# A graph layer on one core: the score column turned by VectorE and copied by GpSimd instead of transposed by TensorE

## The chip, the core and the metric

The kernel runs on one core of a Trainium2 chip. The metric is device time in microseconds. In the text and the profile PE is TensorE, DVE is VectorE, ACT is ScalarE, POOL is GpSimd and SP is SyncE.

## The reference

Sixteen graphs of 512 nodes with 256 features, all in float32. For each graph, with X its nodes and A its adjacency:

```python
Xw = X @ Wv + bv
sj = Xw @ aw[:d, 0]
si = Xw @ aw[d:, 0]
e = leaky_relu(sj[:, None, :] + si[:, :, None] + ab[0], negative_slope=0.2)
alpha = A * exp(e)
transition = alpha / (sum(alpha, axis=-1) + 1e-12)
for k in range(3):
    H = H + Xk @ Wk[k] + bk[k]
    Xk = transition @ Xk
out = layernorm(X + relu(H))
```

## The kernel before

A graph's 512 nodes are four blocks of 128, and its products are in three families, each with operands split in a high and a low part (three matmuls for one product):

- products_a (lines 292 to 304): the node features times Wk[1] and Wk[2], 512 columns, block b into PSUM bank b % 2 of ps_a. A block has 6 matmuls. ACT empties the bank (leave_a, line 457), and DVE takes the low part from it (g2_low, line 627); block 2 waits for g2_low of block 0, whose bank it takes.
- products_b (line 306), "the small product": features times Wk[0] and the two score vectors, 258 columns, 6 matmuls a block, into the one bank ps_b. DVE adds the bias and moves it to g0s (leave_b, line 618). Columns SJ and SI of g0s hold the two scores of each node, one node a partition.
- apply_1 and apply_2 (lines 336 and 359): the transposed transition matrix times the features, 12 matmuls of 256 or 258 columns a block, into ps_u.

The matrix alpha is made from the scores: ACT computes exp(-0.8 * si + sj) for each of four blocks (exponential, line 474), with si along the free dimension and the same in all partitions, sj one number a partition; DVE takes the maximum with a factor and multiplies by the adjacency (times_adj, line 632); ACT and DVE split it (alpha_high, alpha_low). The row of si is what the change is about. Before, PE makes it (spread_si, line 326): four transposes of the column, broadcast to 128 columns, into the bank ps_z:

```python
for b in range(NB):
    end = nc.tensor.transpose(ps_z[:, b * P:(b + 1) * P],
                              g0s[u][:, b, SI:SI + 1].to_broadcast([P, P]), ident[:, :])
end.then_inc(z_done, 4)
```

The order of each engine's work is written out by hand; semaphores tie the engines. The loop has 14 steps (seven passes with two halves). A step with number g4 finishes graph g4 (apply_2, hidden, residual, then mean and norm on POOL and deviation and normalise on ACT), is in the middle of the next graph (products_a, apply_1), and prepares the one after (products_b, the row of si, the exponentials, the first half of times_adj, split of x). Graph numbers count in fours. PE's order within a step: products_a blocks 1 and 2, products_b 0, products_a 3, apply_2 0, 1, 2, products_b 1, apply_2 3, products_b 2, apply_1 0, products_b 3, apply_1 1, the transposes, apply_1 2, products_a 0 of the graph after, apply_1 3.

ACT's order at a step's end: factor, split of x, four exponentials, two deviations of the graph being finished; the next step begins with leave_a(0). DVE's: leave_b(3), residual(3), split of x, times_adj(0), row_sums(0), invert(0), combine(0); the next step begins with g2_low(0).

## Time and profile before

| | |
|---|---|
| median of 3 runs | 346.98 us (346.96 to 347.08) |
| profiled execution | 347.81 us |
| its span, first to last instruction | 346.0 us |
| mean granted clock of PE | 0.996 |
| PE busy | 336.0 us, 97% of the span |
| DVE busy | 255.8 us, 74% |
| ACT busy | 215.4 us, 62% |
| POOL busy | 48.4 us, 14% |

The span is what the trace covers; the execution's time has 1.8 us more around it. Busy time counts instructions that compute; matmuls are pipelined, so that the length of one in the timeline (0.28 us) is more than the distance to the next (0.12 us). Timelines are in us from the span's start.

### The profile page before, as it was taken

To read this page: it belongs to the slowest core of one execution; us is meant where nothing else is said; L and a number is where in the kernel's file an instruction comes from. 1 tells how busy PE (TensorE), PEld (TensorE's weight loads), DVE (VectorE), ACT (ScalarE), POOL (GpSimd) and SP (SyncE) were. 2 spreads that over 40 slices of the span, in tenths; PEclk is the share of its full clock that TensorE was granted. 3 is DMA by queue.
4 is the path that set the end of the run, shared out by engine and by line. 5 is a ranking of instruction groups with operands and counts; after the bars stand their busy time and mean duration, and the time that the engine had idled before them with its cause. 6 is when DMAs were issued, how large, how long until landed. Compare 5 with 4: busy or idle time off the path is not lost.

```text
span 346.0 us, 7220 instructions
## 1 busy us (share of the span) xinstructions
PE 336.0 (97%) x2400; PEld 316.9 (92%) x2400; DVE 255.8 (74%) x603; ACT 215.4 (62%) x484; POOL 48.4 (14%) x139
## 2 busy tenths in 40 slices
PE   7999999999999999999999999999999999999991
PEld 6899999989999998999999899999989999898990
DVE  1586878687787868778786887778788777876863
ACT  3476267465875646677564766756576674657655
POOL 1202010111110011111011111101111100111232
PEclk9999999999999999999999999999999999999998
DMA  7614602507052150704316070340706134012013
GB/s 262 284 48 196 243 3 95 210 0 304 0 213 91 62 241 0 303 0 179 124 30 273 0 294 9 138 165 16 287 0 258 45 114 190 0 61 63 16 48 123
DMA packets 10885, 43.15 MB, mean 125 GB/s; under 512 B 1269, under 2 KB 2552, under 8 KB 8824
## 3 DMA queue, kind: packets, MB, share of 16 engines
q1 hardware_dynamic: 8168, 35.13, 26.6%
q10 hardware_dynamic: 2704, 7.87, 5.8%
q8 instruction: 5, 0.08, 0.1%
q14 instruction: 8, 0.07, 0.1%
HBM read 34.61 MB, written 8.39 MB: 124 GB/s over the span
## 4 chain that ended last, share of the span: by engine, by line
PE 95%; DMA 2%; DVE 1%; ACT 1%; POOL 1%; issue 0%; ACTq 0%; POOLq 0%; DVEq 0%
PE ps_u L350 9%; PE ps_u L354 9%; PE ps_u L352 9%; PE ps_a L302 9%; PE ps_a L300 9%; PE ps_a L301 9%; PE ps_u L367 9%; PE ps_u L366 9%; PE ps_u L365 9%; PE ps_b L322 4%; PE ps_b L321 4%; PE ps_b L320 4%; PE ps_z L332 2%; DMA xT_in<-xT_dram 2%; PE ps_u L320 1%; PE ps_u L321 1%
## 5 line engine op out<-in xcount | busy, mean ns | idle before, releaser
L350 PE MATMUL ps_u<-g_hi,al_hi 128*128 128x258 f32 x256 | 73.7, 288 | 0.0
L354 PE MATMUL ps_u<-g_hi,al_lo 128*128 128x258 f32 x256 | 72.2, 282 | 0.0
L352 PE MATMUL ps_u<-g_lo,al_hi 128*128 128x256 f32 x256 | 72.0, 281 | 0.0
L367 PE MATMUL ps_u<-v_hi,al_lo 128*128 128x256 f32 x252 | 71.1, 282 | 0.0
L365 PE MATMUL ps_u<-v_hi,al_hi 128*128 128x256 f32 x252 | 71.0, 282 | 0.0
L366 PE MATMUL ps_u<-v_lo,al_hi 128*128 128x256 f32 x252 | 70.7, 281 | 0.0
L300 PE MATMUL ps_a<-w_hi,xT_hi 128*128 128x512 f32 x128 | 50.8, 397 | 0.0
L302 PE MATMUL ps_a<-w_hi,xT_lo 128*128 128x512 f32 x128 | 50.7, 396 | 0.0
L301 PE MATMUL ps_a<-w_lo,xT_hi 128*128 128x512 f32 x128 | 50.7, 396 | 0.0
L639 DVE SCALAR_TENSOR_TENSOR alpha<-alpha,factors,adj_in 128x512 f32<-128x512 f32 x64 | 45.3, 749 | 7.0 <-ACT alpha L480 6.3
L352 PEld LDWEIGHTS ps_u<-g_lo,al_hi 128*128 128x128 f32 x256 | 48.6, 190 | 0.7
L350 PEld LDWEIGHTS ps_u<-g_hi,al_hi 128*128 128x128 f32 x256 | 48.3, 189 | 0.7
L463 ACT ACTIVATE g_hi<-ps_a 128x256 fp32r<-128x256 f32 x64 | 24.8, 387 | 38.4 <-PE ps_a L302 38.4
L366 PEld LDWEIGHTS ps_u<-v_lo,al_hi 128*128 128x128 f32 x252 | 47.8, 190 | 0.7
L354 PEld LDWEIGHTS ps_u<-g_hi,al_lo 128*128 128x128 f32 x256 | 48.4, 189 | 0.0
L365 PEld LDWEIGHTS ps_u<-v_hi,al_hi 128*128 128x128 f32 x252 | 47.4, 188 | 0.7
L367 PEld LDWEIGHTS ps_u<-v_hi,al_lo 128*128 128x128 f32 x252 | 47.2, 187 | 0.0
L624 DVE TENSOR_TENSOR g0s<-ps_b,bias_row 128x258 f32<-128x258 f32 x56 | 23.8, 424 | 24.4 <-PE ps_b L322 23.0
L512 ACT ACTIVATE res<-y,shift,rstd 128x256 f32<-128x256 f32 x63 | 34.4, 595 | 11.0 <-POOL shift L275 11.0
L480 ACT ACTIVATE alpha<-ps_z,g0s 128x512 f32<-128x512 f32 x64 | 39.0, 689 | 3.6 <-PE ps_z L332 2.4
L471 ACT ACTIVATE factors<-g0s 128x8 f32<-128x8 f32 x16 | 3.4, 211 | 59.3 <-DVE g0s L624 52.0
L645 DVE TENSOR_TENSOR al_lo<-alpha,al_hi 128x1024 fp32r<-128x1024 f32 x32 | 38.9, 1216 | 0.2
(78 smaller groups left out, 657.5 us busy)
## 6 DMA issues: line engine op xcount, KB each, us to landing
adj_in<-adjT_dram SPq DMA_DIRECT2D x16, 1024.0 KB, 4.8
x_in<-x_dram SPq DMA_DIRECT2D x16, 512.0 KB, 5.5
xT_in<-xT_dram SPq DMA_DIRECT2D x15, 512.0 KB, 6.2
out_dram<-res ACTq DMA_DIRECT2D x14, 512.0 KB, 2.8
w_raw<-Wk_dram SPq DMA_DIRECT2D x3, 256.0 KB, 4.7
xT_in<-xT_dram ACTq DMA_DIRECT2D x2, 256.0 KB, 5.6
out_dram<-res SPq DMA_DIRECT2D x1, 512.0 KB, 3.1
out_dram<-res SPq DMA_DIRECT2D x2, 256.0 KB, 2.0
```

What stands on the lines that cost most here:

```text
L300: nc.tensor.matmul(bank, xT_hi[u][:, k, rows], w_hi[:, k, 0:WA], start=k == 0, stop=False)
L301: nc.tensor.matmul(bank, xT_hi[u][:, k, rows], w_lo[:, k, 0:WA], start=False, stop=False)
L302: end = nc.tensor.matmul(bank, xT_lo[u][:, k, rows], w_hi[:, k, 0:WA], start=False, stop=k == KB - 1)
L350: nc.tensor.matmul(ps_u[:, b, 0:U1], al_hi[u][:, j, cols], g2_hi[u][:, j, :], start=j == 0, stop=False)
L352: nc.tensor.matmul(ps_u[:, b, 0:D], al_hi[u][:, j, cols], g2_lo[u][:, j, :], start=False, stop=False)
L354: end = nc.tensor.matmul(ps_u[:, b, 0:U1], al_lo[u][:, j, cols], g2_hi[u][:, j, :], start=False, stop=j == NB - 1)
L365: nc.tensor.matmul(bank, al_hi[u][:, j, cols], v_hi[u][:, j, :], start=j == 0, stop=False)
L366: nc.tensor.matmul(bank, al_hi[u][:, j, cols], v_lo[u][:, j, :], start=False, stop=False)
L367: end = nc.tensor.matmul(bank, al_lo[u][:, j, cols], v_hi[u][:, j, :], start=False, stop=j == NB - 1)
L480: nc.scalar.activation(alpha[:, b, :], ps_z[:, :], ACT.Exp, scale=-0.8, bias=g0s[u][:, b, SJ:SJ + 1])\
L639: nc.vector.scalar_tensor_tensor(alpha[:, b, :], alpha[:, b, :], factors[u][:, b, 0:1], adj_in[u][:, b, :], ALU.max, ALU.mult).then_inc(al ...
L645: nc.vector.tensor_tensor(al_lo[u][:, rows, :], alpha[:, rows, :], al_hi[u][:, rows, :].bitcast(F32), ALU.subtract).then_inc(al_ready, 2)
```

## The change

- In the loop the transposes of spread_si are gone; only the first two graphs, ahead of the loop, still use them (spread_early_si, into bank 0 of ps_b, as ps_z is gone).
- DVE turns the column, as broadcast to 32 columns, in squares of 32 x 32 (turn_si): each partition of a quadrant of 32 then holds the 32 scores of that quadrant, for four blocks (128 numbers).
- POOL copies these from quadrant to quadrant (spread_si): eight copies of 32 partitions x 128 numbers and two of 64 partitions x 256, each waiting for the one before. They stand at the start of POOL's round, ahead of the means.
- The exponentials read the result si_wide in SBUF and not ps_z in PSUM.
- ps_b has two banks; products_b has its blocks 1, 2 and 3 earlier in PE's order.
- On DVE leave_b(2) and (3) move forward with them, and the first half of times_adj goes behind combine(0).

```diff
@@ gpsimd
+            def spread_si(g4):
+                if not isinstance(g4, int) or g4 > 8:
+                    pool.wait_ge(norm_ready, done(g4, -8))
+                else:
+                    pool.wait_ge(x_split, 12)
+                pool.wait_ge(si_turned, done(g4, -4))
+                for q in range(P // SQUARE):
+                    for n, to in ((2 * q, q), (2 * q + 1, q ^ 1)):
+                        if n > 0:
+                            pool.wait_ge(si_copied, 10 * g4 + 4 * n - 80)
+                        nc.gpsimd.tensor_scalar(si_wide[to * SQUARE:(to + 1) * SQUARE, q, :, :],
+                                                si_turn[q * SQUARE:(q + 1) * SQUARE, :, :], 1.0, None, ALU.mult)\
+                            .then_inc(si_copied, 4)
+                for n, here, there in ((8, 0, 2), (9, 2, 0)):
+                    pool.wait_ge(si_copied, 10 * g4 + 4 * n - 80)
+                    nc.gpsimd.tensor_scalar(si_wide[there * SQUARE:(there + 2) * SQUARE, here:here + 2, :, :],
+                                            si_wide[here * SQUARE:(here + 2) * SQUARE, here:here + 2, :, :], 1.0,
+                                            None, ALU.mult).then_inc(si_copied, 4)
+                pool.wait_ge(si_copied, 10 * g4 - 40)
...
+            def both(g4, prepare=True):
+                if prepare:
+                    spread_si(g4 + 8)
                 mean(g4, 0)
@@ tensor
                 if not start:
-                    pe.wait_ge(g0s_ready, done(g4, b))
+                    pe.wait_ge(g0s_ready, done(g4, b - 1))
...
-                bank = ps_u[:, b, 0:WB] if start else ps_b[:, 0:WB]
+                bank = ps_u[:, b, 0:WB] if start else ps_b[:, b % 2, 0:WB]
...
                     apply_2(g4, u, 0)
+                    products_b(g4 + 8, u, 1)
                     apply_2(g4, u, 1)
                     apply_2(g4, u, 2)
-                    products_b(g4 + 8, u, 1)
+                    products_b(g4 + 8, u, 2)
                     apply_2(g4, u, 3)
-                    products_b(g4 + 8, u, 2)
+                    products_b(g4 + 8, u, 3)
                     apply_1(g4 + 4, 1 - u, 0)
-                    products_b(g4 + 8, u, 3)
                     apply_1(g4 + 4, 1 - u, 1)
-                    spread_si(g4 + 8, u)
                     apply_1(g4 + 4, 1 - u, 2)
@@ scalar
+                elif b == 0:
+                    act.wait_ge(si_copied, 10 * g4 - 40)
+                    act.wait_ge(al_ready, g4)
+                result, scores = alpha[:, b, :], ps_b[:, 0, :]
+                if not early:
+                    result = result.rearrange("p (b q f) -> p b q f", b=NB, f=SQUARE)
+                    scores = si_wide[:, :, :, :].rearrange("p q b f -> p b q f")
@@ vector
+            def turn_si(g4, u):
+                dve.wait_ge(g0s_ready, done(g4, 4))
+                dve.wait_ge(exp_done, g4)
+                nc.vector.transpose(si_turn[:, :, :], g0s[u][:, :, SI:SI + 1].to_broadcast([P, NB, SQUARE]))\
+                    .then_inc(si_turned, 4)
...
                 hidden(g4, u, 2)
+                if prepare:
+                    leave_b(g4 + 8, u, 2)
                 residual(g4, u, 0, x_loads)
                 hidden(g4, u, 3)
                 if prepare:
-                    leave_b(g4 + 8, u, 2)
+                    leave_b(g4 + 8, u, 3)
+                    turn_si(g4 + 8, u)
                 residual(g4, u, 1, x_loads)
                 residual(g4, u, 2, x_loads)
-                if prepare:
-                    leave_b(g4 + 8, u, 3)
                 residual(g4, u, 3, x_loads)
                 if split:
                     split_x(g4 + 12, 1 - u)
-                if prepare:
-                    times_adj(g4 + 8, u, 0, adj_loads)
                 row_sums(g4 + 4, 1 - u, 0)
                 invert(g4 + 4, 1 - u, 0)
                 combine(g4 + 4, 1 - u, 0)
+                if prepare:
+                    times_adj(g4 + 8, u, 0, adj_loads)
```

DVE, end of a step in the loop, before (h is hidden, g0s leave_b, y residual, xT_lo the split of x, alpha times_adj):

```order
L677 SCALAR_TENSOR_TENSOR h<-ps_u,rcp,g0s 128x256 [waits t2_done]
L620 REGISTER_ALU
L624 TENSOR_TENSOR g0s<-ps_b,bias_row 128x258 [waits h_done,wb_done]
L689 SCALAR_TENSOR_TENSOR y,y_sum<-h,x_in 128x256 [waits h_done] x2
L620 REGISTER_ALU
L624 TENSOR_TENSOR g0s<-ps_b,bias_row 128x258 [waits h_done,wb_done]
L689 SCALAR_TENSOR_TENSOR y,y_sum<-h,x_in 128x256 [waits h_done]
L614 REGISTER_ALU [waits x_split]
L615 TENSOR_TENSOR xT_lo<-xT_in,xT_hi 128x1024 [waits xh_ready]
L637 REGISTER_ALU [waits factors_done,exp_done]
L639 SCALAR_TENSOR_TENSOR alpha<-alpha,factors,adj_in 128x512 [waits adj_loaded0]
L639 SCALAR_TENSOR_TENSOR alpha<-alpha,factors,adj_in 128x512
```

The same place after the change:

```order
L720 SCALAR_TENSOR_TENSOR h<-ps_u,rcp,g0s 128x256 [waits t2_done]
L656 REGISTER_ALU
L660 TENSOR_TENSOR g0s<-ps_b,bias_row 128x258 [waits h_done,wb_done]
L667 STREAM_TRANSPOSE si_turn<-g0s 128x128 [waits exp_done,g0s_ready]
L732 SCALAR_TENSOR_TENSOR y,y_sum<-h,x_in 128x256 [waits h_done] x3
L650 REGISTER_ALU [waits x_split]
L651 TENSOR_TENSOR xT_lo<-xT_in,xT_hi 128x1024 [waits xh_ready]
L695 SCALAR_TENSOR_TENSOR denom<-factors,ps_u 128x2 [waits t1_done]
L701 RECIPROCAL rcp<-denom 128x2 [waits denom_done]
L707 SCALAR_TENSOR_TENSOR v<-ps_u,rcp,g_1 128x256 [waits rcp_done]
L707 SCALAR_TENSOR_TENSOR v<-ps_u,rcp,g_1 128x256
```

The last leave_b is now next to the one before, with the turn right behind it and ahead of three residuals, and alpha no longer stands between xT_lo and denom.

POOL, start of a round in the loop after the change (before, the round began with the two rows of minus_mean):

```order
L293 TENSOR_SCALAR si_wide<-si_turn 32x128 [waits si_copied]
L297 REGISTER_ALU
L298 TENSOR_SCALAR si_wide<-si_wide 64x256 [waits si_copied]
L297 REGISTER_ALU
L298 TENSOR_SCALAR si_wide<-si_wide 64x256 [waits si_copied]
L301 REGISTER_ALU
L259 REGISTER_ALU [waits si_copied]
L262 TENSOR_SCALAR minus_mean<-y_sum 128x2 [waits norm_ready,y_done]
L262 TENSOR_SCALAR minus_mean<-y_sum 128x2 [waits y_done]
```

Here stand the last three of the ten copies, each with its own wait for si_copied, and behind them the two means with which the round began before.

## Rows read from the trace of the kernel before

**Rows 1.** The page: busy shares, and engine shares of the chain that ended last
```profile
PE 336.0 (97%) x2400; PEld 316.9 (92%) x2400; DVE 255.8 (74%) x603; ACT 215.4 (62%) x484; POOL 48.4 (14%) x139
...
PE 95%; DMA 2%; DVE 1%; ACT 1%; POOL 1%; issue 0%; ACTq 0%; POOLq 0%; DVEq 0%
```

**Rows 2.** Chain that ended last, in order of time: start us, us, what (transposes)
```profile
148.76 0.44 PE ps_z L332 x4
...
169.18 0.44 PE ps_z L332 x4
```

**Rows 3.** Timeline of PE: start us, us, engine, line, operation, tiles, shapes, count
```profile
195.54 0.40 PE L300 MATMUL ps_a<-w_hi,xT_hi 128*128 128x512 f32 x1
...
206.25 0.28 PE L350 MATMUL ps_u<-g_hi,al_hi 128*128 128x258 f32 x1
...
207.69 0.29 PE L320 MATMUL ps_b<-w_hi,xT_hi 128*128 128x258 f32 x1
...
208.41 0.28 PE L350 MATMUL ps_u<-g_hi,al_hi 128*128 128x258 f32 x1
```

**Rows 4.** Timeline of DVE, 192 to 211 us (idle before it in brackets)
```profile
192.69 0.15 DVE L652 SCALAR_TENSOR_TENSOR denom<-factors,ps_u 128x2 f32<-128x2 f32 x1
192.94 0.17 DVE L658 RECIPROCAL rcp<-denom 128x2 f32<-128x2 f32 x1
...
194.04 0.42 DVE L629 TENSOR_TENSOR g_lo<-ps_a,g_hi 128x256 fp32r<-128x256 f32 x1
...
207.57 0.08 DVE L689 DVE_READ_ACCUMULATOR y<-h,x_in 128x1 f32 x1
...
208.61 0.43 DVE L624 TENSOR_TENSOR g0s<-ps_b,bias_row 128x258 f32<-128x258 f32 x1 [0.61 <-PE ps_b L322]
...
210.46 1.23 DVE L615 TENSOR_TENSOR xT_lo<-xT_in,xT_hi 128x1024 fp32r<-128x1024 f32 x1 [1.08 <-ACT xT_hi L455]
```

**Rows 5.** Timeline of ACT, 189.5 to 194 us
```profile
190.06 2.42 ACT L480 ACTIVATE alpha<-ps_z,g0s 128x512 f32<-128x512 f32 x4
...
193.34 0.39 ACT L463 ACTIVATE g_hi<-ps_a 128x256 fp32r<-128x256 f32 x1
```

**Rows 6.** Timeline of POOL, 193 to 211 us
```profile
193.62 0.19 POOL L266 TENSOR_SCALAR var_eps<-dev_sum 128x2 f32<-128x2 f32 x1 [4.29 <-ACT res L502]
193.98 0.71 POOL L271 TENSOR_TENSOR rstd<-var_eps,minus_half 128x2 f32<-128x2 f32 x1 [0.17 <-POOL var_eps L266]
...
207.81 0.26 POOL L258 TENSOR_SCALAR minus_mean<-y_sum 128x2 f32<-128x2 f32 x1 [3.46 <-DVE y L689]
```

**Rows 7.** Groups of POOL instructions: count | busy us, mean ns | idle before
```profile
L250 POOL TENSOR_TENSOR xT_lo<-xT_in,xT_hi 128x1024 fp32r<-128x1024 f32 x2 | 4.7, 2374 | 22.1 <-ACT xT_hi L455 22.1
L237 POOL TENSOR_SCALAR_AFFINE_SELECT ident<-ident 128x128 f32<-128x128 f32 x1 | 0.3, 292 | 0.1
...
L235 POOL MEMSET ones<- 128x128 f32 x1 | 0.2, 205 | 0.0
L241 POOL MEMSET g_hi<- 128x8 f32 x2 | 0.1, 106 | 0.0
```

**Rows 8.** Timeline of DVE and POOL, 323.9 to 325.3 us
```profile
323.97 1.22 DVE L645 TENSOR_TENSOR al_lo<-alpha,al_hi 128x1024 fp32r<-128x1024 f32 x1
...
324.49 0.75 POOL L266 TENSOR_SCALAR var_eps<-dev_sum 128x2 f32<-128x2 f32 x1 [6.96 <-ACT res L502]
```

**Rows 9.** Timeline of PE at the start and at the end
```profile
8.99 0.42 PE L321 MATMUL ps_u<-w_lo,xT_hi 128*128 128x258 f32 x1
9.21 0.42 PE L322 MATMUL ps_u<-w_hi,xT_lo 128*128 128x258 f32 x1
...
13.03 0.28 PE L321 MATMUL ps_u<-w_lo,xT_hi 128*128 128x258 f32 x1
...
338.02 0.28 PE L367 MATMUL ps_u<-v_hi,al_lo 128*128 128x256 f32 x1
```

**Rows 10.** Window: us, PE, PEld, DVE, ACT, POOL busy, PEclk, DMA share, GB/s
```profile
342.50:343.50 1.00, 0.00 (x0) 0.00 (x0) 0.41 (x1) 0.56 (x1) 0.24 (x2) 0.80 0.27 102
```

More of the change, by code:

```diff
@@ L284, in _ @@
             both(0)
-            with pool.Fori(4, 4 * G - 4, 4) as g4:
+            with pool.Fori(4, 4 * G - 8, 4) as g4:
                 both(g4)
+            both(4 * G - 8, prepare=False)
             norm(4 * G - 4, 0)
@@ L324, in products_b, with spread_early_si @@
                 end.then_inc(wb_done, 1)
-            def spread_si(g4, u):
+            def spread_early_si(g4, u):
                 pe.wait_ge(g0s_ready, done(g4, 4))
-                if not isinstance(g4, int) or g4 > 0:
+                if g4 > 0:
                     pe.wait_ge(exp_done, g4)
                 for b in range(NB):
-                    end = nc.tensor.transpose(ps_z[:, b * P:(b + 1) * P],
+                    end = nc.tensor.transpose(ps_b[:, 0, b * P:(b + 1) * P],
                                               g0s[u][:, b, SI:SI + 1].to_broadcast([P, P]), ident[:, :])
@@ L384, in _ @@
                 for e in range(KB):
-                    end = nc.tensor.matmul(ps_z[:, 2 * k:2 * k + 2], wvT[:, e, k * P:(k + 1) * P], a_bv_sb[:, e, 0:2],
+                    end = nc.tensor.matmul(ps_b[:, 1, 2 * k:2 * k + 2], wvT[:, e, k * P:(k + 1) * P], a_bv_sb[:, e, 0:2],
                                            start=e == 0, stop=e == KB - 1)
@@ L393, in _ @@
             pe.wait_ge(rows_loaded, 32)
-            nc.tensor.matmul(ps_b[:, 0:D + 2], ones[0:STEPS, :], bk_ab[:, :], start=True, stop=False)
+            nc.tensor.matmul(ps_b[:, 0, 0:D + 2], ones[0:STEPS, :], bk_ab[:, :], start=True, stop=False)
             for e in range(KB):
-                end = nc.tensor.matmul(ps_b[:, D:D + 2], a_bv_sb[:, e, 2:3].to_broadcast([P, P]), a_bv_sb[:, e, 0:2],
+                end = nc.tensor.matmul(ps_b[:, 0, D:D + 2], a_bv_sb[:, e, 2:3].to_broadcast([P, P]), a_bv_sb[:, e, 0:2],
                                        start=False, stop=e == KB - 1)
@@ L441, in _ @@
             pe.wait_ge(g0s_ready, 4 * G)
-            apply_2(LOOPED, 0, 3, bank=ps_b[:, 0:D])
+            apply_2(LOOPED, 0, 3, bank=ps_b[:, 0, 0:D])
             for sources in (ALL[:2], ALL[2:]):
@@ L474, in exponential @@
             def exponential(g4, u, b):
-                if b == 0:
+                early = isinstance(g4, int) and g4 < 8
+                if b == 0 and early:
                     act.wait_ge(z_done, done(g4, 4))
-                    if not isinstance(g4, int) or g4 > 0:
+                    if g4 > 0:
                         act.wait_ge(al_ready, g4)
-                nc.scalar.activation(alpha[:, b, :], ps_z[:, :], ACT.Exp, scale=-0.8, bias=g0s[u][:, b, SJ:SJ + 1])\
+                elif b == 0:
[5 more added lines that the diff above has]
+                    scores = si_wide[:, :, :, :].rearrange("p q b f -> p b q f")
+                nc.scalar.activation(result, scores, ACT.Exp, scale=-0.8, bias=g0s[u][:, b, SJ:SJ + 1])\
                     .then_inc(exp_done, 1)
@@ L622, in leave_b @@
                     dve.wait_ge(h_done, done(g4, b - 7))
-                bank = ps_u[:, b, 0:WB] if start else ps_b[:, 0:WB]
+                bank = ps_u[:, b, 0:WB] if start else ps_b[:, b % 2, 0:WB]
                 nc.vector.tensor_tensor(g0s[u][:, b, :], bank, bias_row[:, :], ALU.add)\
                     .then_inc(g0s_ready, 1)
+            def turn_si(g4, u):
[3 more added lines that the diff above has]
+                    .then_inc(si_turned, 4)
             def g2_low(g4, u, b):
@@ L695, in _ @@
                 nc.vector.tensor_scalar(w_raw[:, :, WA + D + a],
-                                        ps_z[:, 0:2 * KB].rearrange("p (k a) -> p k a", a=2)[:, :, a], scale, None,
+                                        ps_b[:, 1, 0:2 * KB].rearrange("p (k a) -> p k a", a=2)[:, :, a], scale, None,
                                         ALU.mult).then_inc(setup, 1)
@@ L814, in _ @@
             combine(LOOPED + 4, 1, 1)
-            hidden(LOOPED, 0, 3, bank=ps_b[:, 0:D])
+            hidden(LOOPED, 0, 3, bank=ps_b[:, 0, 0:D])
             residual(LOOPED, 0, 3, 8 * G)
```

16 lines of the change are left out of this document (10 added, 6 removed).

## The prediction

> **What bounds the kernel now.** I read the page first, then the chain of waits, then the timelines of one step on each engine. The page shows TensorE (PE) busy 97% of the span and owner of 95% of the chain that ended last [rows 1]; DVE, ACT and POOL have room. In the chain the four transposes of one step stand 20.42 us after those of the step before, and take 0.44 us of it each time [rows 2]. So a step of the loop lasts 20.42 us, all of it PE work: without transposes PE alone would need 20.42 - 0.44 = 19.98 us.
>
> What the busy shares don't show is the circle through the other engines. The third block of products_a in a step (call it pa2) needs the PSUM bank that leave_a(0) and g2_low(0) empty, and ACT comes to leave_a(0) late. Follow it in one step. The first exponential starts at 190.06, leave_a(0), behind the other three and two deviations, at 193.34 [rows 5]; g2_low(0) runs 194.04 to 194.46 on DVE [rows 4]; PE starts pa2 at 195.54 [rows 3]. From the first exponential to the release is thus **4.40 us**, and the release comes 1.08 us before PE wants it. That 1.08 us is all the room there is.
>
> **The change, part by part.** *Transposes out of the loop:* 14 of the 16 groups go (two stay ahead of the loop), 14 x 0.44 = 6.2 us off PE. This is the whole possible gain.
>
> *The small product moved forward:* same matmuls, other order. Its last block (b3) ran from 207.69 to 208.41, behind the first apply_1 block, which took 206.25 to 207.69 [rows 3]; now it stands ahead of it. By those rows pa2 to the end of b3 is the stretch 195.54 to 206.25 plus 0.72 = 11.43 us. leave_b(3) starts 0.20 us after the next matmul's start (208.41 to 208.61) [rows 3, 4]. Two banks take the waits on leave_b out of PE's way. None of this costs PE time. For DVE the order around it changes, with no work added but the turn; hidden(3) and alpha_low, laid out from the same rows, still end before their users want them.
>
> *times_adj(0) behind combine(0):* two DVE operations are moved, and they end well before leave_a(0), so I cost them at nothing; the cover is ACT's two last exponentials and deviations. On POOL the copies go in ahead of minus_mean, which the deviations on ACT wait for: it ends about 0.4 us behind the last copy, when ACT has its four exponentials still to do, so this too costs nothing.
>
> *The new path of the score column.* Write LT for the time from the start of leave_b(3) to the first exponential. It has five parts.
> 1. leave_b(3), 0.43 us; a dependent DVE operation starts 0.10 us after its producer's end (denom 192.69 + 0.15, reciprocal at 192.94) [rows 4]; the 128-column turn, for which no row exists: between 0.15 us for 2 columns and 0.42 for 256 [rows 4], I take 0.28; and 0.16 us from DVE's end to POOL's start (207.57 + 0.08, then 207.81) [rows 4, 6]. Together 0.97.
> 2. Ten POOL copies, each waiting for the one before. The cheapest pitch of two dependent POOL operations that the trace has is 193.62 to 193.98, 0.36 us for 2 columns: 0.19 of work and 0.17 of hand-over [rows 6]. Columns: the fills give (205 - 106) / 120 = 0.83 ns a column, and the one select that reads and writes 128 columns takes 0.29 [rows 7]. I take 0.31 for the eight copies of 128 columns and 0.40 for the two of 256, as nearest to that select. 8 x 0.48 + 0.57 + 0.40 = 4.81 us. Bounds: below, fills' prices (0.205 and 0.31), 3.79 us; above, the slope of the two-input subtract, (2374 - 190) / 1022 = 2.14 ns a column [rows 7], so 0.46 and 0.73, 6.67 us.
> 3. Contention. A POOL operation that meets a DVE operation with two SBUF inputs stands: var_eps took 0.75 us in place of 0.19 and ended at 325.24, 0.05 after alpha_low (323.97 + 1.22) [rows 8]; minus_mean beside a residual took 0.26 [rows 6]. The copies start as DVE does three residuals and then the split of x, 1.23 us [rows 4], all with two SBUF inputs. Laid out behind one another the third copy ends 3.14 us after leave_b(3)'s start and not 2.24: 0.90 us lost. Bounds: 0 if the copies get in first, up to 2.
> 4. 0.03 us to wake ACT, an estimate from how closely its starts follow POOL's ends.
>
> LT = 0.97 + 4.81 + 0.90 + 0.03 = **6.71 us**. In the step shown it was 1.9 (208.61 to 210.48, 20.42 behind 190.06), and x's split on ACT filled that time.
>
> The SBUF page of the Trainium skill (SBUF — State Buffer, "Who interferes with whom") says that such a DVE instruction and a reading GpSimd one exclude each other for the whole instruction, whichever starts first. By that rule the loss may fall on DVE instead: no loss here would make the sum below 12.6 us smaller.
>
> **The sum.** The circle is now: 0.20 (release to PE's next matmul, an estimate: a hand-over and a weight load) + 11.43 + 0.20 + LT + 4.40 = 16.23 + LT, with the exponentials costed as before although they read SBUF now. With LT = 6.71 a step takes **22.94 us**; PE stands for 22.94 - 19.98 = 2.96 of them, ahead of pa2. Against 20.42 that is 2.52 us more, 14 times: +35.3 us. The profiled execution took 347.81 us, so 383.1; the median of the runs is 346.98, 0.83 less, so **382** us.
>
> Break-even is LT = 4.19; the full gain needs LT of 3.75 or less. Even ten copies at the 2-column pitch and no contention give 1.00 + 9 x 0.36 + 0.19 = 4.43, a step of 20.66, and +3.4 us.
>
> The GpSimd page of the Trainium skill (GPSIMD Engine Reference, "Elementwise — side-by-side cycle accounting") gives 1.8 cycles an element as the best case of a tight loop, which is 1.5 ns at its 1.2 GHz. An estimate by that page: copies of 0.38 and 0.57 us, a chain of 5.71 us, and 12.6 us more than my sum, 395.
>
> **The rivals.**
> - *Copies win the port* (POOL first, DVE waits; the split of x has time). LT 5.81, step 22.04, +22.7: 370. For it: each copy is short and asks again at once. Against: the two rows above, in which DVE was first and POOL stood.
> - *The copies are slow*, near the two-input slope: LT 8.57, step 24.80, +61.3: 408. Against: one input only.
> - *PE's clock falls in the pause.* At the start, matmuls of 258 columns stood 0.22 us apart (8.99, 9.21) [rows 9] against 0.12 now (six in 0.72) [rows 3]: the two levels, 1.2 and 2.4 GHz. At the end, PE's last matmul ended at 338.30 and the granted clock fell within 342.5 to 343.5 [rows 9, 10], over 4 us later. The pause here is 3.0 us, shorter; if the clock did fall, the stretch of low pace would be that of the start, 8.99 to 13.03 [rows 9], 4.0 us, of which 1.8 are lost in each step: +25, 407. The TensorE page of the Trainium skill (TensorE: Matmul & The Clock Gate, Part 1) has an idle engine return to 1.2 GHz, the same risk.
> - *The chain hides* (other side). If a dependent copy costs under 0.32 us, hand-over included, LT falls under 4.19 and the kernel is faster; under 0.275 it is PE-bound again: 346.98 - 6.2 = 340.8. For it: 32 partitions instead of 128, and POOL's spans are rough. Against: 0.36 was measured with 2 columns, and these have 128 and 256.
>
> **How the numbers follow.** Forecast with its own spread 0.50, copies win 0.19, slow copies 0.08, clock 0.06, a little slower (the lower bounds) 0.04; faster 0.10; within 0.2% 0.03, since break-even is one point of a wide scale. 0.2%, 0.7 us, is about what a measurement of this kernel can tell. Range: low end by the fills' prices without contention, LT 4.79, step 21.02, +8.4: 355; high end the slow copies, 408. It leaves out the faster cases, no change, and part of slow copies and clock, under 0.2. Faster 0.10, same 0.03, slower 0.87.
>
> **What would show it.** A step of 22 to 24 us; one pause of PE per step, ahead of the third products_a block, released by DVE's g_lo; the first exponential waiting for POOL 6 to 7 us behind leave_b(3); ten copies 0.4 to 0.6 us apart, longer beside residuals and split; PE's chain share down, POOL's up by some 5 us a step. The prediction is wrong if copies stand under 0.32 us apart, if PE pauses elsewhere (ahead of apply_2 for v_lo, say), or if the granted clock drops within steps.

## The result, and the profile after

The change makes the kernel slower: 442.57 us (median of 4 runs, 442.28 to 443.06) against 347.03 (346.96 to 347.26) for the kernel before on the same chip. The ratio is 1.2747, with a 95% interval of 1.2714 to 1.2781; +95.5 us in place of the forecast +35. The profiled execution's span is 440.7 us, and its mean granted clock 0.886 in place of 0.996. The direction was forecast, the size was not: 442.57 lies above the range's upper end, 408.

From the page of the changed kernel: busy shares, the granted clock in 40 slices, the chain by engine, and three groups with what ended the idle time before them. They answer to [rows 1] and [rows 7].

```profile
PE 359.4 (82%) x2344; PEld 331.2 (75%) x2344; DVE 266.4 (60%) x617; ACT 215.7 (49%) x484; POOL 147.9 (34%) x279
...
PEclk9999979699796987969889698896988969889697
...
PE 45%; POOL 20%; ACT 10%; issue 7%; DVE 4%; POOLq 1%; ACTq 0%; DVEq 0%
...
L328 PE MATMUL ps_a<-w_hi,xT_hi 128*128 128x512 f32 x128 | 62.2, 486 | 71.3 <-DVE g_lo L672 71.3
...
L293 POOL TENSOR_SCALAR si_wide<-si_turn 32x128 f32<-32x128 f32 x112 | 67.6, 603 | 72.2 <-DVE si_turn L667 57.0
...
L516 ACT ACTIVATE alpha<-si_wide,g0s 128x512 f32<-128x512 f32 x56 | 35.8, 710 | 102.0 <-POOL si_wide L298 102.0
```

PE has fallen from 95% of the chain to 45%, and POOL, ACT and DVE have come in: the circle through the other engines decides. PE waits 71.3 us in 14 places, all ahead of products_a and all for DVE's g_lo; ACT waits 102.0 us for the last copy. And the clock row, which was at 9 throughout but for its last slice, now dips again and again. The 112 narrow copies take 603 ns each.

Two rows of the chain give the step. leave_b(3) of two steps in a row, from the chain that ended last (start us, us, what); they answer to the transposes of [rows 2]:

```profile
206.35 0.44 DVE g0s L660
...
233.65 0.44 DVE g0s L660
```

27.30 us a step here (27.29 over several) and not 20.42. Over 14 steps that is 96.2 us, all of the difference. Now once round the circle. DVE's timeline, then POOL's (start us, us, engine, line, operation [idle before <- releaser]):

```profile
206.35 0.43 DVE L660 TENSOR_TENSOR g0s<-ps_b,bias_row 128x258 f32<-128x258 f32 x1 [0.23 <-PE ps_b L350]
206.87 0.31 DVE L667 STREAM_TRANSPOSE si_turn<-g0s 128x128 f32<-128x128 f32 x1
...
208.20 1.29 DVE L651 TENSOR_TENSOR xT_lo<-xT_in,xT_hi 128x1024 fp32r<-128x1024 f32 x1
```

```profile
207.34 0.55 POOL L293 TENSOR_SCALAR si_wide<-si_turn 32x128 f32<-32x128 f32 x1 [3.10 <-DVE si_turn L667]
208.05 0.62 POOL L293 TENSOR_SCALAR si_wide<-si_turn 32x128 f32<-32x128 f32 x1 [0.16 <-POOL si_wide L293]
208.82 1.06 POOL L293 TENSOR_SCALAR si_wide<-si_turn 32x128 f32<-32x128 f32 x1 [0.15 <-POOL si_wide L293]
210.04 0.52 POOL L293 TENSOR_SCALAR si_wide<-si_turn 32x128 f32<-32x128 f32 x1 [0.16 <-POOL si_wide L293]
...
213.44 0.86 POOL L298 TENSOR_SCALAR si_wide<-si_wide 64x256 f32<-64x256 f32 x1 [0.15 <-POOL si_wide L293]
214.46 0.86 POOL L298 TENSOR_SCALAR si_wide<-si_wide 64x256 f32<-64x256 f32 x1 [0.15 <-POOL si_wide L298]
```

An undisturbed narrow copy takes 0.52 to 0.53 us, a wide one 0.86, a hand-over 0.15. The third copy takes 1.06: it began while DVE's split of x (208.20 to 209.49) ran, and ended at 209.88, 0.39 us behind it. The ten take 7.98 us, from 207.34 to 215.32. ACT's timeline, DVE's row of the release, and PE's timeline; they answer to [rows 5, 4, 3]:

```profile
215.34 2.56 ACT L516 ACTIVATE alpha<-si_wide,g0s 128x512 f32<-128x512 f32 x4 [7.24 <-POOL si_wide L298]
...
218.79 0.36 ACT L491 ACTIVATE g_hi<-ps_a 128x256 fp32r<-128x256 f32 x1
```

```profile
219.45 0.42 DVE L672 TENSOR_TENSOR g_lo<-ps_a,g_hi 128x256 fp32r<-128x256 f32 x1 [1.24 <-ACT g L492]
```

```profile
214.44 0.40 PE L330 MATMUL ps_a<-w_hi,xT_lo 128*128 128x512 f32 x1
219.93 0.80 PE L328 MATMUL ps_a<-w_hi,xT_hi 128*128 128x512 f32 x1 [5.10 <-DVE g_lo L672]
220.53 0.63 PE L329 MATMUL ps_a<-w_lo,xT_hi 128*128 128x512 f32 x1
220.95 0.63 PE L330 MATMUL ps_a<-w_hi,xT_lo 128*128 128x512 f32 x1
...
224.38 0.42 PE L329 MATMUL ps_a<-w_lo,xT_hi 128*128 128x512 f32 x1
224.63 0.40 PE L330 MATMUL ps_a<-w_hi,xT_lo 128*128 128x512 f32 x1
```

The four exponentials start 8.99 us after leave_b(3), and PE stands 5.49 us from one start to the next. Behind the pause matmuls of 512 columns start 0.43 us apart (220.53, 220.95); from 224.38 on it is 0.25 and less. That is the lower of PE's two clock levels, 1.2 GHz, for 4.5 us in this step (219.93 to 224.38). From the release to leave_b(3) it is thus 233.65 - 219.87 = 13.78 us, where 0.20 + 11.43 + 0.20 = 11.83 had been laid out at full clock.

So 27.30 = 16.23 + 8.99 (LT) + 0.13 (from the first exponential to the release, 4.53 and not 4.40) + 1.95 (what is left). That the last term is the low clock is shown below, with the pause filled.

### The profile page after: what moved, and what is told of

Same layout as the page of the kernel before. It is cut to its first block, busy times and chain, and to the rows that moved or that the text cites. A ratio compares the mean times of both kernels' runs of the same rounds, so it can differ in the third digit from the quotient of the medians.

```text
span 440.7 us, 7537 instructions
## 1 busy us (share of the span) xinstructions
PE 359.4 (82%) x2344; PEld 331.2 (75%) x2344; DVE 266.4 (60%) x617; ACT 215.7 (49%) x484; POOL 147.9 (34%) x279
## 4 chain that ended last, share of the span: by engine, by line
PE 45%; POOL 20%; ACT 10%; issue 7%; DVE 4%; POOLq 1%; ACTq 0%; DVEq 0%
POOL si_wide L293 14%; PE ps_u L394 6%; PE ps_u L395 6%; PE ps_u L393 6%; PE ps_a L328 6%; POOL si_wide L298 5%; ACT alpha L516 5%; PE ps_a L329 4%; PE ps_a L330 4%; PE ps_b L350 3%; PE ps_b L349 3%; ACT res L538 3%; PE ps_b L348 3%; DVE g_lo L672 1%; DVE g0s L660 1%
## 5 line engine op out<-in xcount | busy, mean ns | idle before, releaser
L328 PE MATMUL ps_a<-w_hi,xT_hi 128*128 128x512 f32 x128 | 62.2, 486 | 71.3 <-DVE g_lo L672 71.3
L293 POOL TENSOR_SCALAR si_wide<-si_turn 32x128 f32<-32x128 f32 x112 | 67.6, 603 | 72.2 <-DVE si_turn L667 57.0
L328 PEld LDWEIGHTS ps_a<-w_hi,xT_hi 128*128 128x128 f32 x128 | 29.4, 230 | 81.1 <-DVE g_lo L672 77.4
L516 ACT ACTIVATE alpha<-si_wide,g0s 128x512 f32<-128x512 f32 x56 | 35.8, 710 | 102.0 <-POOL si_wide L298 102.0
L378 PE MATMUL ps_u<-g_hi,al_hi 128*128 128x258 f32 x256 | 72.4, 283 | 0.0
L270 POOL TENSOR_SCALAR var_eps<-dev_sum 128x2 f32<-128x2 f32 x32 | 6.4, 199 | 169.2 <-ACT res L538 168.9
L329 PE MATMUL ps_a<-w_lo,xT_hi 128*128 128x512 f32 x128 | 57.9, 452 | 0.0
L330 PE MATMUL ps_a<-w_hi,xT_lo 128*128 128x512 f32 x128 | 57.4, 449 | 0.0
L672 DVE TENSOR_TENSOR g_lo<-ps_a,g_hi 128x256 fp32r<-128x256 f32 x64 | 27.0, 422 | 46.6 <-ACT g L492 46.6
L394 PEld LDWEIGHTS ps_u<-v_lo,al_hi 128*128 128x128 f32 x252 | 47.7, 189 | 0.7
```

The lines of the kernel that those rows point to most:

```text
L293: nc.gpsimd.tensor_scalar(si_wide[to * SQUARE:(to + 1) * SQUARE, q, :, :], si_turn[q * SQUARE:(q + 1) * SQUARE, :, :], 1.0, None, ALU.mult)\
L328: nc.tensor.matmul(bank, xT_hi[u][:, k, rows], w_hi[:, k, 0:WA], start=k == 0, stop=False)
L329: nc.tensor.matmul(bank, xT_hi[u][:, k, rows], w_lo[:, k, 0:WA], start=False, stop=False)
L330: end = nc.tensor.matmul(bank, xT_lo[u][:, k, rows], w_hi[:, k, 0:WA], start=False, stop=k == KB - 1)
L378: nc.tensor.matmul(ps_u[:, b, 0:U1], al_hi[u][:, j, cols], g2_hi[u][:, j, :], start=j == 0, stop=False)
L394: nc.tensor.matmul(bank, al_hi[u][:, j, cols], v_lo[u][:, j, :], start=False, stop=False)
```

## The experiments

Twelve kernels. Ratios are to the kernel before on the same chip, whose median stood between 347.01 and 347.31 us. Diffs are excerpts, and edits are against the changed kernel unless said.

### Which part of the loss is whose

**No copies.** POOL's ten copies go, and the row is zeros; the exponentials wait for the turn alone.

```diff
+            nc.gpsimd.memset(si_wide[:, :, :, :], 0.0).then_inc(si_copied, 4)
...
-                if prepare:
-                    spread_si(g4 + 8)
...
-                    act.wait_ge(si_copied, 10 * g4 - 40)
+                    act.wait_ge(si_turned, done(g4, -4))
+                    act.wait_ge(si_copied, 4)
```

> The ten POOL copies are left out: si_wide is filled once with zeros, so the rows of si are not the graph's, and the exponentials wait for the turn alone. All else of the change stays. Theory 1 (the circle leave_b(3), turn, ten copies, exponentials, leave_a(0), g2_low(0), pa2 bounds the step, and the low clock follows from its pause): the first exponential waits only for ACT's split of x, PE is bound again at 19.98 us a step, so 346.98 - 6.2 = 341 us, clock above 0.99. Rival (the forward move of the small product, the order of DVE or exponentials out of SBUF cost time by themselves): the time stays above 347, by several us.

340.25 us (339.94 to 343.44), ratio 0.9797 [0.978, 0.9813], clock 0.997, and no pause of PE in the loop. The whole loss, 442.57 - 340.25 = 102.3 us, hangs on the copies; the rest of the change is worth what it takes off PE. 340.8 was the time forecast for a hidden chain.

**PE's pause filled.** 22 more matmuls of 512 columns stand in the pause, into a free bank that nobody reads before it is written anew.

```diff
+FILL = 22
...
-                    products_a(g4 + 4, 1 - u, ALL[1:3])
+                    products_a(g4 + 4, 1 - u, ALL[1:2])
+                    pe.wait_ge(g0s_ready, done(g4, 7))
+                    for _ in range(FILL):
+                        nc.tensor.matmul(ps_b[:, 0, :], xT_hi[1 - u][:, 0, 0:P], w_hi[:, 0, 0:WA], start=True, stop=True)
+                    products_a(g4 + 4, 1 - u, ALL[2:3])
```

> The change as it is, with 22 added matmuls of 512 columns (0.235 us each, 5.2 us) in PE's pause ahead of the third products_a block, into a bank that is free there; their result is overwritten. They keep PE at work. Theory 1 (part of the loss, about 2.0 us a step, is PE at 1.2 GHz behind its pause): the step falls from 27.3 to 25.3 us, 14 x 2.0 = 28 us less, 415 us, with 0.2 us of idle time before that block. Rival (the clock loss lies in other engines' waiting anyway, or the fill delays the circle): 440 us or more.

422.95 us (421.55 to 425.38), ratio 1.2207 [1.2165, 1.2248], clock 0.990. PE's timeline behind the added matmuls:

```profile
162.96 0.50 PE L329 MATMUL ps_a<-w_hi,xT_hi 128*128 128x512 f32 x1
163.29 0.39 PE L330 MATMUL ps_a<-w_lo,xT_hi 128*128 128x512 f32 x1
163.52 0.39 PE L331 MATMUL ps_a<-w_hi,xT_lo 128*128 128x512 f32 x1
```

The circle from leave_b(3) to the release is as long as it was (8.99 and 4.54 us), but the pace behind it is full (0.23), and a step takes 25.29 us: 27.29 - 25.29 = 2.00 us a step is the price of the low clock. That the time is 8 above the expected 415 has two places: the first fill (31.20 to 36.33) stands where there was no pause, 5.1 us, and the last pause is not filled. So 13 times 2.00 less 5.1 is 21 us, and 19.6 came.

**Copies of two columns.** Same ten copies, waits and places; each moves 2 columns, the wide ones too, and the rest of the row is zeros.

```diff
-                        nc.gpsimd.tensor_scalar(si_wide[to * SQUARE:(to + 1) * SQUARE, q, :, :],
-                                                si_turn[q * SQUARE:(q + 1) * SQUARE, :, :], 1.0, None, ALU.mult)\
+                        nc.gpsimd.tensor_scalar(si_wide[to * SQUARE:(to + 1) * SQUARE, q, 0, 0:2],
+                                                si_turn[q * SQUARE:(q + 1) * SQUARE, 0, 0:2], 1.0, None, ALU.mult)\
...
```

> The ten copies stay, with their waits, but each moves 2 columns and not 128 or 256; the rest of the row is zero, so the scores are not the graph's. Theory 1 (a copy costs a fixed 0.2 us, a hand-over of 0.16 and 2.6 ns a column): copies stand 0.36 us apart, first exponential 4.5 to 4.6 us behind leave_b(3), a step of about 20.9 to 21.0, 354 us, clock above 0.98. Rival (the price is per instruction with 32 partitions, or per cross-quadrant copy, whatever its width): copies stay at 0.5 us each and the time above 400.

383.02 us (381.82 to 383.93), ratio 1.1042 [1.1013, 1.107], clock 0.953. POOL's timeline, DVE's split of x, and PE's timeline:

```profile
204.56 1.08 POOL L294 TENSOR_SCALAR si_wide<-si_turn 32x2 f32<-32x2 f32 x1 [0.15 <-POOL si_wide L294]
205.80 0.20 POOL L294 TENSOR_SCALAR si_wide<-si_turn 32x2 f32<-32x2 f32 x1 [0.15 <-POOL si_wide L294]
206.16 0.21 POOL L294 TENSOR_SCALAR si_wide<-si_turn 32x2 f32<-32x2 f32 x1 [0.15 <-POOL si_wide L294]
```

```profile
204.35 1.23 DVE L652 TENSOR_TENSOR xT_lo<-xT_in,xT_hi 128x1024 fp32r<-128x1024 f32 x1
```

```profile
210.59 0.40 PE L331 MATMUL ps_a<-w_hi,xT_lo 128*128 128x512 f32 x1
212.83 0.49 PE L329 MATMUL ps_a<-w_hi,xT_hi 128*128 128x512 f32 x1 [1.84 <-DVE g_lo L673]
```

Undisturbed the pitch is 0.36 us, as [rows 6] had it. The columns are the rest: (0.53 - 0.21) / 126 = 2.5 ns each. But the copy of 2 columns that meets the split of x still takes 1.08 us: it ends at 205.64, and the split at 205.58. POOL stands until the DVE instruction is done, however little it has to move. LT is 5.7 us. The expected 354 was missed by 29, by two things. The contention remained (LT is 1.1 to 1.2 us above the expected 4.5 to 4.6); and a pause of 2.24 us from start to start was enough for the clock to fall in most steps. Steps of 22.04 us (16.23 + 0.13 + 5.7 = 22.06: the sum holds) stand beside steps of 23.56, in which it fell.

### What a copy costs

**Another operation.** The same copies as a plain copy in place of a multiplication by 1.0.

```diff
-                        nc.gpsimd.tensor_scalar(si_wide[to * SQUARE:(to + 1) * SQUARE, q, :, :],
-                                                si_turn[q * SQUARE:(q + 1) * SQUARE, :, :], 1.0, None, ALU.mult)\
+                        nc.gpsimd.tensor_copy(si_wide[to * SQUARE:(to + 1) * SQUARE, q, :, :],
+                                              si_turn[q * SQUARE:(q + 1) * SQUARE, :, :])\
...
```

> The same ten copies as plain copies and not as multiplications by 1.0; nothing else changes. Theory A (the 2.6 ns a column that the ten copies cost belong to the path of that operation on POOL): a plain copy costs what the select costs, 0.29 us for 128 columns and about 0.45 for 256, the first exponential starts 6.3 us behind leave_b(3), the step is 22.7 us and 1 to 2 us of low clock more: 380 to 407 us. Theory B (any POOL instruction that reads and writes 32 partitions in another quadrant costs this): copies stay at 0.53 and 0.86 us, 440 to 445 us.

394.83 us (394.67 to 395.95), ratio 1.1386 [1.1361, 1.1411]. POOL's and PE's timelines:

```profile
212.04 4.10 POOL L293 COPY si_wide<-si_turn 32x128 f32<-32x128 f32 x8 [3.07 <-DVE si_turn L667]
216.26 0.92 POOL L298 COPY si_wide<-si_wide 64x256 f32<-64x256 f32 x2
```

```profile
221.81 0.62 PE L328 MATMUL ps_a<-w_hi,xT_hi 128*128 128x512 f32 x1 [2.27 <-DVE g_lo L672]
222.23 0.63 PE L329 MATMUL ps_a<-w_lo,xT_hi 128*128 128x512 f32 x1
```

Eight in 4.10 us, hand-overs and contention included (6.0 before: 207.34 to 213.29), two wide ones in 0.92 (1.88 before); the groups give means of 395 ns for 32 x 128 and 396 for 64 x 256. LT is 6.2 us, a step 24.0, PE's pause 2.66 from start to start, and the clock still falls: the matmuls behind it stand 0.42 us apart. So the price lay in the operation, and 47.7 us of the loss with it.

**One wait for eight.** The waits between the narrow copies go, whose sources and targets don't touch, and the one between the two wide ones.

```diff
-                        if n > 0:
-                            pool.wait_ge(si_copied, 10 * g4 + 4 * n - 80)
...
-                    pool.wait_ge(si_copied, 10 * g4 + 4 * n - 80)
+                    if n == 8:
+                        pool.wait_ge(si_copied, 10 * g4 + 4 * n - 80)
```

> The change with the waits between the eight narrow copies taken away (they write different places and read what DVE turned, so none needs another); the wide ones still wait for all eight. Theory A (one POOL instruction at a time; only the hand-over of 0.15 us goes, seven times): the first exponential 7.9 to 8.0 us behind leave_b(3), a step of 26.2 us, 428 us. Theory B (copies of different partitions overlap within POOL when nothing makes them wait): the eight take 2 us or less, the first exponential comes 5 to 6 us behind leave_b(3), 365 to 390 us. The Trainium skill (GPSIMD Engine Reference, Instruction dispatch) says that a core of GpSimd starts its next instruction when it has done its own share, which is theory B if the copies fall to different cores.

443.98 us (441.45 to 444.56), ratio 1.2799 [1.2777, 1.2821]. POOL's timeline, and PE's pause:

```profile
206.35 5.56 POOL L291 TENSOR_SCALAR si_wide<-si_turn 32x128 f32<-32x128 f32 x8 [3.10 <-DVE si_turn L666]
212.06 1.80 POOL L297 TENSOR_SCALAR si_wide<-si_wide 64x256 f32<-64x256 f32 x2 [0.15 <-POOL si_wide L291]
```

```profile
218.49 0.80 PE L327 MATMUL ps_a<-w_hi,xT_hi 128*128 128x512 f32 x1 [4.65 <-DVE g_lo L671]
```

The eight don't overlap, even between different quadrants: they take 5.56 us in place of 5.95, so that less than half of seven hand-overs of 0.15 is saved. PE's pause is 0.44 us shorter (5.05). Yet the step is 27.28 us, as before, and the expected 428 us were missed.

**The split of x behind times_adj(0)** on DVE, out of the copies' way.

```diff
-                if split:
-                    split_x(g4 + 12, 1 - u)
                 row_sums(g4 + 4, 1 - u, 0)
...
                     times_adj(g4 + 8, u, 0, adj_loads)
+                if split:
+                    split_x(g4 + 12, 1 - u)
```

> The change, with DVE's split of x moved from ahead of combine(0) to behind times_adj(0). Nothing is left out. Theory 1 (the third copy's 1.06 us in place of 0.53 is POOL standing while DVE's split reads two SBUF inputs, as the rows of var_eps showed): the third copy takes 0.53 us, the first exponential comes 0.5 us sooner, 14 x 0.5 = 7 us less, 435 us. Rival (the first copies are slow for a reason of their own, or the contention moves to other copies): no change, 441 to 444 us.

442.94 us (440.5 to 444.45), ratio 1.2759 [1.2709, 1.2809]. The third copy and PE's pause:

```profile
206.56 0.52 POOL L293 TENSOR_SCALAR si_wide<-si_turn 32x128 f32<-32x128 f32 x1 [0.16 <-POOL si_wide L293]
```

```profile
217.12 0.79 PE L328 MATMUL ps_a<-w_hi,xT_hi 128*128 128x512 f32 x1 [4.54 <-DVE g_lo L672]
...
222.41 0.56 PE L328 MATMUL ps_a<-w_hi,xT_hi 128*128 128x512 f32 x1
222.81 0.40 PE L329 MATMUL ps_a<-w_lo,xT_hi 128*128 128x512 f32 x1
```

The contention with the split is gone (0.52 for 1.06), LT is 8.44 (204.10 to 212.53), the pause 4.95. So the copies did as the theory said, but the time didn't follow: the step is again 27.27. The stretch of low pace lasts 5.5 us here (217.12 to some 222.6), and it was 4.5. By the circle's sum the low clock costs 27.28 - 24.80 = 2.5 us a step here and 2.4 in the kernel above, in place of 1.95: the 0.5 us less of waiting came back as more time at low pace. All three kernels begin with shorter steps (26.08 us here, 26.40 in the kernel above, 26.87 in the changed one, between the ends of the first two pauses in the loop) and creep up to 27.3. Why they end on the same step isn't settled; the traces show only that the clock came back about 10 us behind the pause's start in each (224.4 - 214.4, 222.6 - 212.2, 223.9 - 213.5).

### Hiding the chain

**Copies on DVE**, behind the turn.

```diff
+                dve.wait_ge(si_turned, done(g4, -4))
+                for q in range(P // SQUARE):
+                    for to in (q, q ^ 1):
+                        nc.vector.tensor_scalar(si_wide[to * SQUARE:(to + 1) * SQUARE, q, :, :],
+                                                si_turn[q * SQUARE:(q + 1) * SQUARE, :, :], 1.0, None, ALU.mult)\
+                            .then_inc(si_copied, 4)
...
```

> The same ten copies, done by DVE behind the turn, with one wait ahead of the eight and one ahead of the two wide ones. Order of everything else as in the change. Theory 1 (POOL's price of a copy is the cause, and on DVE a copy of 128 columns costs some 0.25 us, of 256 some 0.4): the first exponential starts 3.7 to 4.6 us behind leave_b(3), a step of 20.1 to 21.0 us, 342 to 355 us. Rival (moving 32 partitions to another quadrant is slow on any engine): copies of 0.5 us, above 390 us.

348.72 us (348.46 to 348.96), ratio 1.0049 [1.0032, 1.0066]. DVE's timeline:

```profile
208.35 1.97 DVE L649 TENSOR_SCALAR si_wide<-si_turn 32x128 f32<-32x128 f32 x8
210.42 0.61 DVE L654 TENSOR_SCALAR si_wide<-si_wide 64x256 f32<-64x256 f32 x2
...
214.49 1.41 DVE L670 SCALAR_TENSOR_TENSOR alpha<-alpha,factors,adj_in 128x512 f32<-128x512 f32 x2
215.81 0.42 DVE L660 TENSOR_TENSOR g_lo<-ps_a,g_hi 128x256 fp32r<-128x256 f32 x1
```

0.25 us a narrow copy, LT 3.7. But the 2.6 us push all that DVE does behind them: times_adj(0) ends as g2_low(0) should long have run, PE still pauses 0.78 us ahead of pa2, and the step is 20.57.

**times_adj(0) behind g2_low(0)**, on top of that.

```diff
                 g2_low(g4 + 4, 1 - u, 0)
+                if not isinstance(g4, int) or g4 > 0:
+                    times_adj(g4 + 4, 1 - u, 0, adj_loads)
...
-                if prepare:
-                    times_adj(g4 + 8, u, 0, adj_loads)
```

> The run with copies on DVE, and the first half of times_adj moved behind g2_low(0) of the next step. Nothing is left out. In the run before, the first exponential came 3.7 us behind leave_b(3), which by the circle's sum would be a step of 20.0; it was 20.57, as DVE did combine(0) and times_adj(0) late and only then g2_low(0). Theory 1: with that out of the way the step is 19.98 to 20.05 us and the time 341 to 343 us, faster than both kernels. Rival (the copies' 2.7 us on DVE move the pause to another place, such as v_low ahead of apply_2): 346 us or more.

352.27 us (351.76 to 355.79), ratio 1.0149 [1.011, 1.0189]: the expected 341 to 343 us were missed, and it is slower than without the move. The pause has moved on by one products_a block (PE's timeline): g2_low(1), at 202.49, is now the late one, behind times_adj.

```profile
202.95 0.50 PE L305 MATMUL ps_a<-w_hi,xT_hi 128*128 128x512 f32 x1 [0.51 <-DVE g_lo L660]
```

**The exponentials later.** Exponentials and the first deviations go behind leave_a(0) and (1), and v_high, of the next step; times_adj(0) follows them on DVE. That takes the copies out of the circle through leave_a(0). ACT's loop is also written out in this kernel and in the three built on it; what that alone does was not run.

```diff
@@ scalar
                 v_high(g4, u, 1)
+                if not first:
+                    for b in range(NB):
+                        exponential(g4 + 4, 1 - u, b)
+                    deviations(g4 - 4, 1 - u, 0, stores)
                 leave_a(g4 + 4, 1 - u, 2)
...
-                if prepare:
-                    for b in range(NB):
-                        exponential(g4 + 8, u, b)
-                deviations(g4, u, 0, stores)
@@ vector
                 v_low(g4, u, 1)
+                if not isinstance(g4, int) or g4 > 0:
+                    times_adj(g4 + 4, 1 - u, 0, adj_loads)
                 g2_low(g4 + 4, 1 - u, 2)
...
-                if prepare:
-                    times_adj(g4 + 8, u, 0, adj_loads)
```

> The change with all its copies, but ACT does the four exponentials and the two deviations behind leave_a(0), leave_a(1) and both v_high of the next step, and DVE the first half of times_adj behind v_low(1). Nothing is left out. Theory 1 (only the place of the copies in the circle of pa2 costs): the 9 us from leave_b(3) to the first exponential lie beside apply_1 and products_a, and the step is PE-bound again or nearly, 20.0 to 20.6 us: 341 to 349 us. Rival (POOL's copies are too much work, or alpha comes too late for apply_1): a new pause of PE ahead of apply_1, above 360 us.

360.40 us (359.78 to 361.46), ratio 1.0376 [1.0354, 1.0397]. PE's and DVE's timelines:

```profile
209.00 0.38 PE L348 MATMUL ps_b<-w_hi,xT_hi 128*128 128x258 f32 x1 [1.15 <-DVE g0s L663]
```

```profile
208.52 0.43 DVE L663 TENSOR_TENSOR g0s<-ps_b,bias_row 128x258 f32<-128x258 f32 x1
```

The pause ahead of pa2 is gone, and 82 us with it. The time is the rival's all the same, as a new pause of 1.42 us has come at products_b. There leave_b is late on DVE behind g_lo and alpha_low, which wait for ACT, whose late exponentials and deviations stand ahead of leave_a(2) and (3). The step is 21.35.

**Interleaved.** As that, but leave_a(2) between the second and the third exponential, leave_a(3) behind the fourth, deviations behind alpha_high; on DVE leave_b(2) ahead of alpha_low(1).

```diff
@@ scalar
                 if not first:
-                    for b in range(NB):
-                        exponential(g4 + 4, 1 - u, b)
-                    deviations(g4 - 4, 1 - u, 0, stores)
+                    exponential(g4 + 4, 1 - u, 0)
+                    exponential(g4 + 4, 1 - u, 1)
                 leave_a(g4 + 4, 1 - u, 2)
+                if not first:
+                    exponential(g4 + 4, 1 - u, 2)
+                    exponential(g4 + 4, 1 - u, 3)
                 leave_a(g4 + 4, 1 - u, 3)
@@ vector
-                alpha_low(g4 + 4, 1 - u, 1)
                 hidden(g4, u, 2)
                 if prepare:
                     leave_b(g4 + 8, u, 2)
+                alpha_low(g4 + 4, 1 - u, 1)
```

> As the run with late exponentials, but ACT puts leave_a(2) between the second and third exponential, leave_a(3) behind the fourth, and the first two deviations behind alpha_high; DVE puts alpha_low(1) behind leave_b(2). All ten copies stay, nothing is left out. Theory 1 (a copy chain of 9 us costs nothing once nothing that PE waits for soon stands behind it; the 21.35 us step of the run before came from g_lo, alpha_low and leave_b on DVE standing behind late exponentials and deviations): PE-bound, 19.98 us a step, 341 us, at most 344. Rival (POOL's work itself costs): 350 us or more.

348.42 us (348.11 to 349.46), ratio 1.0034 [0.9989, 1.0079]. That is above the expected 341 to 344. No wait of PE over 0.3 us is left in the loop. Behind the loop stands one of 1.75 us (PE's timeline):

```profile
325.08 0.39 PE L378 MATMUL ps_u<-g_hi,al_hi 128*128 128x258 f32 x1 [1.75 <-DVE h L726]
```

It is 2.03 us from start to start and cost no clock: the matmuls behind it stand 0.12 us apart, and the granted clock is 1.00 from 320 to 340 us. The expectation for the next kernel, which counts 2 us of low clock there, was wrong in that.

**The same behind the loop**, and there apply_2(3) of the last but one graph ahead of apply_1 of the last.

```diff
@@ tensor
+            pe.wait_ge(g0s_ready, 4 * G)
+            apply_2(LOOPED, 0, 3, bank=ps_b[:, 0, 0:D])
             for b in ALL:
                 apply_1(LOOPED + 4, 1, b, after_first=b == 3)
-            pe.wait_ge(g0s_ready, 4 * G)
-            apply_2(LOOPED, 0, 3, bank=ps_b[:, 0, 0:D])
```

> The interleaved run with all ten POOL copies, and the same interleaving behind the loop: exponentials between leave_a(2) and (3), deviations behind alpha_high, and PE's apply_2(3) of the last graph but one ahead of apply_1 of the last. Nothing is left out. Theory 1 (in the interleaved run the loop was PE-bound and the remainder was one pause of 2 us behind the loop and 2 us of low clock after it): 342 to 345 us. Rival (the loop itself still loses): 347 us or more.

346.56 us (346.19 to 349.84, 12 runs), ratio 0.9982 [0.9956, 1.0008]: no difference from the kernel before, and above the expected 342 to 345. ACT's and PE's timelines in the loop:

```profile
194.36 1.34 ACT L516 ACTIVATE alpha<-si_wide,g0s 128x512 f32<-128x512 f32 x2 [1.29 <-POOL si_wide L298]
```

```profile
204.41 0.39 PE L378 MATMUL ps_u<-g_hi,al_hi 128*128 128x258 f32 x1 [0.26 <-DVE al_lo L696]
```

In the later steps PE waits here for alpha_low: 0.26 us, 0.53 from the start of the matmul before instead of 0.12. The ten copies, which with contention fill 8.8 us of a later step (206.20 to 214.96), still make the exponentials wait (1.29 us), and with them times_adj and alpha_low. These steps take 20.6 us.

**The same with plain copies** (the edit of the plain-copy kernel on top of this one), which makes the chain some 3 us shorter.

> The run interleaved to the end, with the ten POOL copies as plain copies instead of multiplications by 1.0. Nothing is left out. Theory 1 (in the loop the chain of copies is off PE's path, so shorter copies win nothing there; behind the loop the last row of si comes 2.8 us sooner, and the last alpha with it, so that PE's pause of 0.9 us, its 2 us of low clock and ACT's late deviations shrink): 342 to 345 us, faster than the kernel before by 2 to 5 us. Rival (the remainder above the run with the fixed row is POOL and ACT work of the last graphs): 346 us or more, no difference from the kernel before.

**341.89 us** (341.36 to 344.85, 6 runs), ratio **0.9854** [0.9814, 0.9894]: 1.5% below the kernel before, a small difference, but the interval lies below 1. From its page, and ACT's timeline:

```profile
PE 328.9 (97%) x2344; PEld 309.9 (91%) x2344; DVE 264.7 (78%) x617; ACT 215.3 (63%) x484; POOL 117.3 (34%) x279
...
PEclk9999999999999999999999999999999999999996
```

```profile
212.58 1.33 ACT L516 ACTIVATE alpha<-si_wide,g0s 128x512 f32<-128x512 f32 x2
213.80 0.38 ACT L491 ACTIVATE g_hi<-ps_a 128x256 fp32r<-128x256 f32 x1
```

The exponentials stand between the leave_a of the next step and wait for nothing; the copies had ended at 209.70. PE doesn't wait in the loop, and its steps are 19.94 us apart (the first copies of nine steps, 104.69 to 284.12), where [rows 2] minus the transposes gave 19.98. The time is at the expected one, but not for the expected reason: shorter copies were to win nothing in the loop, and they took its steps from 20.6 us to 19.94.

## Why the prediction was right and wrong

**Right: what bounds, where it breaks, the circle.** PE had 1.08 us of room, and the new path used it up. The one pause a step came ahead of the third products_a block, released by g_lo, with the first exponential waiting for POOL. The formula 16.23 + LT fits where the clock stayed up, with the 0.13 us of slower exponentials: 22.06 for 22.04 (two columns, the steps without a fall) and 16.36 + 8.99 = 25.35 for 25.29 (filled).

**Right: the smaller terms.** Term 1 was laid out as 0.97 and is 0.99 (the turn takes 0.31 for 0.28). The order around products_b and the move of times_adj(0) cost nothing, as the kernel without copies shows by its 340.25.

**Right in kind, a little large: contention.** 0.90 laid out, 0.67 measured (0.53 of it on the third copy, 0.09 on the second), of which 0.55 went when the split was moved. It fell on POOL, not on DVE. The Trainium skill (SBUF — State Buffer, "Who interferes with whom") has a DVE instruction with two SBUF inputs contend with a GpSimd one that reads SBUF, over ports that it calls an exclusive lock; the copy of 2 columns that took 1.08 us, until the split's end, agrees. The split itself took 1.29 us for 1.23, so what POOL took back is small.

**Wrong: term 2, the price of a copy.** It was put at 0.31 and 0.40 us, by the select of 128 columns as the nearest row [rows 7]. Measured: 0.53 and 0.86, hand-over 0.15 (0.17 was laid out): 8 x 0.53 + 2 x 0.86 + 9 x 0.15 = 7.3 us and not 4.81, +2.5 us a step, 35 us in all. The working had the two-input subtract's slope, 2.14 ns a column, as the upper bound, since a copy has one input; a column costs (0.86 - 0.53) / 128 = 2.6 ns, more than the bound. The operation sets the price: a plain copy of the same data, with the same shapes and one input too, takes 0.40, narrow or wide. The estimate by the GpSimd page of the Trainium skill (GPSIMD Engine Reference, "Elementwise — side-by-side cycle accounting"), 1.8 cycles and so 1.5 ns an element at best, came nearer than the row that was chosen and is still short of these 2.6 ns for the multiplication; the measurement decides.

**Wrong: that the pause would leave the clock alone.** The rival had a chance of 0.06, because the pause was laid out as 3.0 us and the one fall on record, behind the last matmul, was seen only over 4 us later. That row bounds when a fall was seen at the end of the program; it says nothing of the shortest pause that costs the clock. Nor was it the longer pause alone, 5.1 us of waiting in place of 3.0: with plain copies the pause was shorter than the one laid out (2.66), LT was 6.2 and below the forecast 6.71, and the low clock still cost 1.4 us a step and the time was 395 us, not 382. The fall's price was forecast well, 1.8 us a step for 1.95 (2.00 by the filled pause). The rival's case alone, added to the forecast, would have been 407; with the measured copies and contention (LT 8.99) and 0.13 it is 441, close to the 442.57 that ran. The rivals stood side by side, each as an alternative; slow copies and a falling clock came together. The Trainium skill (TensorE: Matmul & The Clock Gate, Part 1) has an idle engine return to 1.2 GHz, and the trace agrees: 0.43 us a matmul of 512 columns behind the pause, 0.23 ahead of it.

The parts, 14 steps each:

| part | forecast, us a step | measured | difference in all, us |
|---|---|---|---|
| ten copies without contention | 4.81 | 7.3 | +35 |
| contention | 0.90 | 0.67 | -3 |
| terms 1 and 4 | 1.00 | 1.02 | 0 |
| first exponential to release | 0 | 0.13 | +2 |
| low clock | 0 | 1.95 | +27 |
| sum | | | +61 |

35 + 61 = 96, and 95.5 was measured. The table divides the step as it ran. It doesn't say what taking one part away would give: with the split moved, 0.55 us of contention went and the step stayed.
